# A software-pipelined state-space layer: the same instructions in other slots

## What was changed

No instruction is added or removed. The input projection, its read-out and the turning of its input move to later slots; the four step projections share slot -13; the third and fourth down projections move one and two slots forward, the last hidden tile one slot forward; three of the second residuals share slot 69, and the first residuals go in pairs to slots 40 and 42. Some gate and up projections, norm pieces and GpSimd products move by up to four slots. Some entries of the bank tables and the semaphore waits follow from the new order of use of the banks.

```diff
-PE_AT = dict(turn0=-29, in_=(-26, -25, -24, -24, -23, -23, -23, -22), conv=(-21, -21, -18, -17), step=(-14, -13, -13, -13), b=-8,
-             z=(11, 20, 27, 35), out=(38, 38, 39, 39), turn1=47, gate=(48, 50, 55, 56, 57, 57), up=(58, 59, 59, 60, 61, 61),
-             down=(63, 63, 65, 67))
-ACT_AT = dict(apply0=-27, turned0=-26, put_in=(-23, -22, -22, -21, -20, -20, -19, -19), put_conv=(-18, -17, -16, -14), silu=-13,
-              pre=(-10, -10, -9, -8), b=-5, exp=-8, log=-6, copy=(9, 17, 25, 33), apply1=46, turned1=50,
-              gate=(51, 52, 58, 59, 60, 60), silu_g=61)
-POOL_AT = dict(scale0=-29, fix=(-5, -5, -5, -2), du=(-3, -2, 0, 1), scale1=48, gate_y=(17, 27, 33, 41))
-DVE_AT = dict(moment0=-31, shift0=-30, pads=-25, onep=-8, delta=(-6, -5, -4, -2), skip=(13, 23, 29, 38), residual=(40, 41, 41, 42),
-              moment1=44, shift1=45, hidden=(61, 61, 62, 62, 63, 64), residual4=(67, 67, 69, 69))
+PE_AT = dict(turn0=-29, in_=(-25, -24, -24, -23, -22, -22, -22, -21), conv=(-21, -21, -18, -17), step=(-13, -13, -13, -13), b=-8,
+             z=(11, 20, 27, 35), out=(38, 38, 39, 39), turn1=47, gate=(48, 50, 55, 55, 57, 57), up=(57, 59, 59, 61, 62, 62),
+             down=(63, 63, 64, 65))
+ACT_AT = dict(apply0=-27, turned0=-24, put_in=(-21, -21, -21, -20, -19, -19, -18, -18), put_conv=(-17, -17, -16, -14), silu=-13,
+              pre=(-10, -10, -9, -8), b=-5, exp=-8, log=-6, copy=(9, 17, 25, 34), apply1=48, turned1=50,
+              gate=(51, 53, 58, 59, 60, 60), silu_g=61)
+POOL_AT = dict(scale0=-28, fix=(-5, -5, -5, -3), du=(-2, -1, 2, 5), scale1=48, gate_y=(17, 27, 34, 39))
+DVE_AT = dict(moment0=-32, shift0=-29, pads=-25, onep=-8, delta=(-6, -5, -4, -2), skip=(14, 23, 29, 38), residual=(40, 40, 42, 42),
+              moment1=44, shift1=46, hidden=(61, 61, 62, 62, 63, 63), residual4=(67, 69, 69, 69))
...
-            out_bank = (2, 0, 2, 0)
-            in_bank = (1, 1, 2, 0, 1, 2, 0, 1)
+            out_bank = (2, 0, 1, 2)
+            in_bank = (0, 1, 2, 0, 1, 2, 0, 2)
...
-            z_bank = (2, 0, 0, 2)
+            z_bank = (1, 0, 0, 2)
...
                 def input_proj(b, m):
                     if m == 0:
-                        pe.wait_ge(xt_ready[0], b * KD + 2)
+                        if at(b, 0):
+                            pe.wait_ge(xt_ready[0], 1)
+                        elif at(b, 1):
+                            pe.wait_ge(xt_ready[0], 3)
+                        else:
+                            pe.wait_ge(x3_ready, (b - 2) * TT + 2)
                     elif m == 1:
-                        pe.wait_ge(in_put, b * 2 * KI + 1)
+                        if at(b, 0):
+                            pe.wait_ge(xt_ready[0], 2)
+                        elif at(b, 1):
+                            pe.wait_ge(xt_ready[0], 4)
+                        else:
+                            pe.wait_ge(x3_ready, (b - 2) * TT + 3)
...
```

More of the change, by code:

```diff
@@ L886, in turn_y @@
                         else:
-                            pe.wait_ge(in_put, (b + 1) * 2 * KI + 6)
+                            pe.wait_ge(in_put, (b + 1) * 2 * KI + 5)
                     elif k == 1:
@@ L931, in turn @@
                                 if at(b, 14):
-                                    pe.wait_ge(x3_ready, 60)
+                                    pe.wait_ge(x3_ready, 58)
                                 elif at(b, 15):
-                                    pe.wait_ge(x3_ready, 64)
+                                    pe.wait_ge(x3_ready, 62)
                                 else:
@@ L938, in turn @@
                                 if at(b, 14):
-                                    pe.wait_ge(x4_ready, 56)
+                                    pe.wait_ge(y_skipped, 61)
                                 elif at(b, 15):
-                                    pe.wait_ge(x4_ready, 60)
+                                    pe.wait_ge(x3_ready, 63)
                                 else:
@@ L960, in input_proj @@
                         else:
-                            pe.wait_ge(x3_ready, (b - 2) * TT + 3)
+                            pe.wait_ge(x3_ready, (b - 2) * TT + 4)
                     elif m == 3:
[L963 to L968, removed]
+                        pe.wait_ge(in_put, b * 2 * KI + 1)
                     elif m == 4:
@@ L975, in input_proj @@
                     elif m == 7:
-                        pe.wait_ge(in_put, b * 2 * KI + 5)
+                        pe.wait_ge(in_put, b * 2 * KI + 6)
                     if m == 0:
@@ L989, in short_conv @@
                     elif k == 1:
-                        pe.wait_ge(in_put, b * 2 * KI + 8)
-                    elif k == 2:
                         if at(b, 0):
-                            pe.wait_ge(in_put, 6)
+                            pe.wait_ge(in_put, 5)
                         else:
                             pe.wait_ge(y_skipped, (b - 1) * KI + 1)
+                    elif k == 2:
+                        pe.wait_ge(in_put, b * 2 * KI + 8)
                     elif k == 3:
@@ L1050, in output_proj @@
                     elif t == 2:
+                        if at(b, 14):
+                            pe.wait_ge(x4_ready, 56)
+                        elif at(b, 15):
+                            pe.wait_ge(x4_ready, 60)
+                        else:
+                            pe.wait_ge(xt_ready[0], (b + 2) * KD + 2)
+                    elif t == 3:
                         pe.wait_ge(x3_ready, b * TT + 1)
-                    elif t == 3:
-                        pe.wait_ge(x3_ready, b * TT + 2)
                     for k in range(KI):
@@ L1073, in gate @@
                         if at(b, 14):
-                            pe.wait_ge(y_skipped, 61)
+                            pe.wait_ge(x3_ready, 60)
                         elif at(b, 15):
-                            pe.wait_ge(x3_ready, 63)
+                            pe.wait_ge(x3_ready, 64)
                         else:
```

## What the kernel has to compute

```python
x = x + ffn(layernorm(x)) ...
# state-space layer: 512 inner channels, 16 states
xh, z = split(layernorm(x) @ W_in + b_in)
xh = silu(depthwise_conv4(xh) + conv_b)
Bmat = (xh @ W_x + b_x)[..., 16:]
delta = softplus(xh @ W_dt + b_dt)
h_t = exp(delta_t * A) * h_(t-1) + delta_t * B_t * xh_t     # 512 steps
y = (h.sum(-1) + xh * D) * silu(z)
x = x + y @ W_out + b_out
# feed-forward
h = silu(layernorm(x) @ wg.T) * (layernorm(x) @ wu.T)
x = x + h @ wd.T
```

## The kernel as it stood

| | |
|---|---|
| time, median of 3 runs | 3274.25 us (3273.5 to 3274.58) |
| the profiled execution | 3274.1 us, span 3272.3 us |
| TensorE matmul busy | 2883.2 us (88%) |
| TensorE weight load busy | 1970.9 us (60%) |
| VectorE busy | 2412.1 us (74%) |
| GpSimd busy | 1838.4 us (56%) |
| ScalarE busy | 1478.6 us (45%) |
| DMA | mean 37 GB/s |

### Its profile

The page is one execution under the profiler, slowest core; times in us unless marked ns, Lnnn a source line. Parts: engine busy times, 40 slices in busy tenths (PEclk is TensorE's granted clock), DMA queues, the critical chain, the costliest instruction groups (busy, mean ns, idle before and its releaser), DMA issues. The chain is left out here.

```text
span 3272.3 us, 36468 instructions
## 1 busy us (share of the span) xinstructions
PE 2883.2 (88%) x12484; PEld 1970.9 (60%) x12484; DVE 2412.1 (74%) x2776; ACT 1478.6 (45%) x2125; POOL 1838.4 (56%) x968
## 2 busy tenths in 40 slices
PE   3788888888888658799999999999999999999988
PEld 3577677777767425555556656656556556565565
DVE  4787878888887337786876876877867868768782
ACT  2111111111111146476566675675675765665751
POOL 0333323333332136876876776867857758767780
PEclk7899999999999879899999999999999999999989
DMA  3000000000000110110110210210201102101100
GB/s 102 7 20 19 13 13 19 19 13 18 20 13 7 52 52 13 53 53 20 71 53 20 72 53 20 72 46 27 72 18 55 62 11 73 52 20 65 52 14 13
DMA packets 58213, 120.00 MB, mean 37 GB/s; under 512 B 8001, under 2 KB 35650, under 8 KB 58050
## 3 DMA queue, kind: packets, MB, share of 16 engines
q1 hardware_dynamic: 54336, 117.88, 10.3%
q10 hardware_dynamic: 3714, 0.05, 0.1%
HBM read 100.62 MB, written 17.30 MB: 36 GB/s over the span
## 5 line engine op out<-in xcount | busy, mean ns | idle before, releaser
L1336 DVE TENSOR_TENSOR_SCAN state<-pd,drive 128x1024 f32<-128x1024 f32 x512 | 1155.9, 2279 | 343.0 <-ACT pd L1174 265.6
L1290 POOL TENSOR_TENSOR drive<-b_all,du 128x1024 f32<-128x1024 f32 x512 | 1209.1, 2384 | 352.5 <-DVE state L1336 352.5
L1174 ACT ACTIVATE pd<-delta,a_neg 128x511 f32<-128x511 f32 x1024 | 661.2, 682 | 278.4 <-DVE state L1336 276.3
L877 PEld LDWEIGHTS py<-ident,state 128*128 128x128 f32 x4096 | 479.2, 145 | 254.5 <-issue 129.0
L877 PE MATMUL py<-ident,state 128*128 128x128 f32 x4096 | 530.3, 280 | 93.5 <-DVE state L1336 79.4
L561 POOL TENSOR_TENSOR prod<-prod 128x512 f32<-128x512 f32 x128 | 256.1, 2029 | 442.5 <-DVE prod L634 442.5
L1027 PE MATMUL pm<-xh,w_dt 128*128 128x512 f32 x512 | 229.3, 602 | 12.3 <-ACT xh L1206 12.3
L982 PE MATMUL pm<-m_xt,w_in 128*128 128x512 f32 x512 | 237.3, 602 | 2.8 <-ACT m_hidden L1198 2.0
L1002 PE MATMUL pm<-m_hidden,tap_diag 128*128 128x512 f32 x512 | 227.8, 593 | 0.8 <-ACT xh L1202 0.8
L1126 PE MATMUL pm<-wd,m_hidden 128*128 128x256 f32 x768 | 189.9, 405 | 34.5 <-DVE m_hidden L1377 34.5
L520 ACT ACTIVATE gated<-ps 128x512 f32<-128x512 f32 x96 | 57.5, 599 | 310.0 <-PE ps L464 263.5
(11 more groups left out here) (150 smaller groups left out, 4367.6 us busy)
## 6 DMA issues: line engine op xcount, KB each, us to landing
b_all<-b_mid SPq DMA_DIRECT2D x128, 512.0 KB, 5.7
x_in<-in_L_attn_a_x SPq DMA_DIRECT2D x16, 512.0 KB, 3.2
x_mid<-x_res SPq DMA_DIRECT2D x16, 512.0 KB, 2.6
x_front<-x_mid SPq DMA_DIRECT2D x16, 512.0 KB, 4.4
x_back<-x_mid SPq DMA_DIRECT2D x16, 512.0 KB, 3.9
out_x<-x_back SPq DMA_DIRECT2D x16, 512.0 KB, 3.2
filt<-in_L_attn_a_filter_time SPq DMA_DIRECT2D x1, 1024.0 KB, 12.7
w_dt<-in_L_attn_b_W_dt SPq DMA_DIRECT2D x1, 1024.0 KB, 14.7
```

The costliest lines, as they stand in the source:

```text
L877: mm = nc.tensor.matmul(ps_y[:, t * P:(t + 1) * P], state[u % STATES][:, j, t * P:(t + 1) * P], ident[:], start=(g == 0 and j == 0 and t = ...
L1174: e = nc.scalar.activation(decay[u % 2][:, j, 1:], delta[p][:, k, 1:], ACT.Exp, scale=a_neg[:, k, n:n + 1])
L1290: nc.gpsimd.tensor_tensor(drive[u % DRIVES][:], b_all[:, g * GN:(g + 1) * GN, :], du[:, k, :].unsqueeze(1).to_broadcast([P, GN, L]), ALU.m ...
L1336: nc.vector.tensor_tensor_scan(state[u % STATES][:].rearrange("p g n -> p (g n)"), decay[u % 2][:].rearrange("p g n -> p (g n)"), drive[u ...
```

## Timing with the edit

Slower: a run takes 0.75% more time than it did.

| | before | after |
|---|---|---|
| time, median | 3273.98 us (3273.5 to 3274.58) | 3298.93 us (3297.33 to 3299.4) |
| ratio, 95% interval | | 1.0075 (1.0058 to 1.0093) |
| span of the profiled execution | 3272.3 us | 3296.9 us |
| VectorE busy | 2412.1 us | 2475.2 us |

Both medians are of four runs. The kernel became 25 us slower. The instructions are the same 36468, yet VectorE is busy 63 us longer: some of its instructions must have taken longer.

A forecast was written before the change was run, and what follows sets the result against it. TensorE was taken to bound the kernel, with only its idle stretches to win. The terms, (0.5 + 0.6) x 14 = 15 us, gave 3259 us, range 3228 to 3284.

The forecast's parts named there:

- TensorE bounds: Steady stretch: TensorE busy 1483.82 of 1560 us; only its idle 6.2 us a sweep can be won, at most 87 us.
- The 0.52 us before the step projections: TensorE's wait for SiLU; all step projections go behind one more state sum, which should cover it.
- The 0.72 us for y_t: Wait for the copy of y_t: two gate projections cover it, most not lasting, as the y transpose awaits the first hidden tile.
- The last hidden tile ahead of the next scan: Before the down projection: TensorE's wait of 1.5 to 4.34 us for the last hidden tile is removed.
- Most of this comes back at the fourth down projection: Moved two units forward, it waits for the first residual, written after VectorE's scan of unit 3, two state sums still to do.
- 0.6 us a sweep stays won at that end: Sweep's end, around the down projections: what is left won after the wait for the first residual, 0.6 us a sweep.
- The strongest way to the other side: Fourth down projection's residual wait, with falling clock, costs 1 us a sweep more than covered waits give: 3288 us; slower 0.24.

## Afterwards

### Why the prediction was wrong

The change was forecast to win 15 us (3259 us, range 3228 to 3284), and the kernel took 3298.93 us, 25 us more than the 3273.98 us of before.

**The main cause of the loss** is the first layer norm's three pieces: VectorE's moments went one unit earlier and GpSimd's scale, which waits for them, one unit later. More of GpSimd's products then lie between the start of the moments and the point where GpSimd stands still, and VectorE's small instructions with two operands in SBUF are held to the end of a product each time. The moments took 8.7 instead of 5.4 us in one sweep of the loop's two and 6.6 instead of 2.9 us in the other, the scans and the residual behind them came late, and TensorE stood there. Put alone into the kernel before, these three moves cost 29 us (3301.89 against 3272.72 us). Putting them back in the changed kernel gave 3246.72 us, and moving only the scale two units earlier 3225.39 us. Over the whole execution VectorE was busy 2475.2 us in the changed kernel and 2407.9 us with the scale alone two units earlier, for the same instructions.

Point by point:

- *TensorE bounds, and only its 6.2 idle us a sweep can be won.* TensorE does bound, but its busy time isn't fixed: as the table below has it, the same matmuls took 120.7 us a sweep before, 122.0 us after and 119.3 us with the scale two units earlier. And at the end of a sweep TensorE already waited on VectorE; there VectorE's time set the sweep, and I didn't follow what the change does to it.
- *The 0.52 us before the step projections is covered.* Right: 6.8 us of this wait in the steady stretch before, none after.
- *The 0.72 us for y_t is covered but mostly doesn't last, as the next y transpose waits for the first hidden tile.* Right in the place, as 0.67 us stands there, but part of it lasted: the waits for y_t and for that tile came to 10.0 + 7.5 us in the steady stretch before and to 5.0 + 8.0 us after.
- *The last hidden tile ahead of the next scan removes the wait before the first down projections.* Right: 30.8 us became 2.1 us.
- *Most of this comes back at the fourth down projection, which needs the first residual; 0.6 us a sweep stays won at that end.* This is the step that failed. The place and the wait were right, 32.9 us stands there. But all the waits at that end (first down projections, state sums, fourth down projection) came to 30.8 + 17.3 = 48.1 us in the steady stretch before and to 2.1 + 44.5 + 32.9 = 79.5 us after: some 2.7 us a sweep more, where 0.6 us less was forecast, because VectorE reached its scans of units 1 to 3 late. The sum held VectorE's chain at its old length; the norm pieces were in the diff and had no term.
- *The strongest way to the other side, 3288 us by that wait and the falling clock.* The mechanism exists: the down projections moved alone made it 3286.61 us, 13.9 us more than before. But it isn't the larger part, as putting them back in the changed kernel won only 10.6 us. The clock adds to it: after TensorE's two waits of a sweep (4.16 and 2.71 us) 12 matmuls took 5.30 us instead of 2.76 us, and the granted clock of the stretch from 2099 to 2117 us was 0.72.

The rest of the change, that is the new slots other than the norm's, is worth having: with the norm pieces back the kernel is 26 us faster than before. The loss is made in the steady sweeps alone. From the second sweep's projection of B to the last one's, 13 sweeps, the changed kernel needs 3106.23 - 1419.78 = 1686.45 us, the kernel before 3075.76 - 1426.13 = 1649.63 us, so 36.8 us more; some 12 us are won back outside, 6.35 us ahead of that stretch and the rest behind it. With the norm pieces put back the same stretch takes 3055.38 - 1412.30 = 1643.08 us: only 6.55 of the 26 us lie in it, 0.5 us a sweep where 1.1 us was forecast, and the others lie outside it, where the forecast had no term.

The Trainium skill, page "SBUF — State Buffer", section "Who interferes with whom", states that a VectorE instruction with two SBUF inputs contends with a GpSimd instruction that reads SBUF. The same page of the Trainium skill, section "Summary: rules for kernel authors", states that the second one to issue blocks until the first has finished. The traces agree: of the instructions that merge the statistics into the moments, L96 to L100 with two SBUF operands took up to 2.39 us beside GpSimd's products of 1.3 to 2.4 us. L101 with one had a median of 0.16 us in every kernel, but took 2.38 us once in each of two kernels, the one with the norm's moves alone and the one with the down projections put back.

How much of it is waiting and how much the clock, the traces tell as an estimate. A sweep is the mean of those 13; busy and idle time of TensorE are those of the stretch from 1400 to 2960 us, divided by the sweeps in it.

| kernel | sweep, us | TensorE busy | idle | granted clock |
|---|---|---|---|---|
| before | 126.90 | 120.7 | 6.2 | 0.99 |
| changed | 129.73 | 122.0 | 7.7 | 0.96 |
| changed, norm pieces put back | 126.39 | 120.8 | 5.6 | 0.98 |
| changed, scale two units earlier | 124.48 | 119.3 | 5.2 | 0.99 |

Of the 2.8 us that the change adds to a sweep, some 1.5 us are waiting and some 1.3 us slower matmuls.

What stays open: the costs don't add up. The norm's moves cost 29 us alone and 52 us in the changed kernel, and no run shows why. Nor did a run test which of the waits lowers the clock.

### What to carry to other kernels

When pieces move between engines' slots, count what the other engine runs while each moved piece is under way, above all small VectorE instructions with two SBUF operands beside GpSimd. A producer on VectorE and its consumer on GpSimd want few GpSimd products between the start of the one and the place of the other: then GpSimd's own wait frees VectorE. Here one slot number, that of the scale, was worth 73.5 us of 3299.

### What the hardware showed that I had not expected

Beside back-to-back products of GpSimd, VectorE gets about one two-operand instruction through per product: four instructions of 0.15 to 0.17 us took 1.20, 1.31, 2.39 and 2.26 us while four products took 1.28, 1.28 and twice 2.3 us. The cost of such small instructions is therefore counted in instructions times the product's length. The scan, which reads its decays from PSUM and one operand from SBUF, stayed between 2.25 and 2.30 us in all its 512 instances, before and after. The statistics, which read one operand, kept to 0.39 to 0.43 us each, 1.38 us for four.
